# The first chunk's first layer in four quarters of 128 columns instead of two halves of 256

**Profile.** The page is one execution under the profiler, slowest core; times in us unless marked ns, Lnnn a source line. Parts: engine busy times, 40 slices in busy tenths (PEclk is TensorE's granted clock), DMA queues, the critical chain, the costliest instruction groups (busy, mean ns, idle before and its releaser), DMA issues. The chain is left out here.

```text
span 1137.9 us, 17493 instructions
## 1 busy us (share of the span) xinstructions
PE 1095.9 (96%) x4502; PEld 766.0 (67%) x4502; DVE 859.8 (76%) x1508; ACT 902.4 (79%) x3242; POOL 689.9 (61%) x612
## 2 busy tenths in 40 slices
PE   1899999999999999999999999999999999999999
PEld 0675666676767767676667866666676876667755
DVE  3596989788886578888786577878788567878960
ACT  1586688898886689898988589888888678889951
POOL 6888888876685447767585365858676522333320
PEclk9999899999999999999999999999999999999999
DMA  7746433334344333333344523233343523212020
GB/s 226 194 96 152 96 86 77 87 76 105 89 111 116 103 94 77 86 77 86 81 109 106 149 68 93 64 88 90 84 110 91 149 76 84 75 37 86 1 111 0
DMA packets 53495, 107.80 MB, mean 95 GB/s; under 512 B 11505, under 2 KB 25201, under 8 KB 52498
## 3 DMA queue, kind: packets, MB, share of 16 engines
q1 hardware_dynamic: 36994, 87.71, 29.2%
q10 hardware_dynamic: 8208, 16.86, 4.8%
q0 software_dynamic: 8192, 2.11, 2.2%
HBM read 102.44 MB, written 4.20 MB: 94 GB/s over the span
## 5 line engine op out<-in xcount | busy, mean ns | idle before, releaser
L532 ACT ACTIVATE batch_sb<-y_act_ps,x0t_sb 128x128 f32<-128x128 f32 x3040 | 812.3, 435 | 147.7 <-PE y_act_ps L869 140.4
L416 POOL TENSOR_TENSOR acc<-acc 128x768 f32<-128x768 f32 (+2 forms) x192 | 245.8, 1280 | 326.2 <-DVE acc L736 284.2
L709 DVE SCALAR_TENSOR_TENSOR batch_sb<-y_dve_ps,x0t_sb,batch_sb 128x128 f32<-128x128 f32 x1024 | 287.2, 343 | 189.9 <-PE y_dve_ps L869 186.5
L402 POOL DMA_INDIRECT xg<-in_table,rows_chunk x256 | 346.0, 1351 | 71.3 <-issue 64.0
L865 PE MATMUL y_act_ps<-w1h,x1h 128*128 128x512 f32 x768 | 350.6, 456 | 7.4 <-DVE x1l L651 3.2
L869 PE MATMUL y_act_ps<-w1h,x1l 128*128 128x512 f32 x768 | 301.9, 393 | 0.0
L867 PE MATMUL y_act_ps<-w1l,x1h 128*128 128x512 f32 x768 | 300.8, 392 | 0.0
L772 PE MATMUL acc<-z,w_sb 128*128 128x512 f32 x510 | 241.7, 594 | 1.6 <-DVE z L642 1.6
L736 DVE TENSOR_TENSOR acc<-acc,batch_sb 128x1536 f32<-128x1536 f32 x120 | 214.4, 1786 | 7.4 <-DVE batch_sb L709 0.6
L865 PEld LDWEIGHTS y_act_ps<-w1h,x1h 128*128 128x128 f32 x768 | 144.7, 188 | 76.8 <-ACT batch_sb L532 27.9
L867 PEld LDWEIGHTS y_act_ps<-w1l,x1h 128*128 128x128 f32 x768 | 145.1, 189 | 47.9 <-issue 24.2
(11 more groups left out here) (82 smaller groups left out, 619.8 us busy)
## 6 DMA issues: line engine op xcount, KB each, us to landing
xs<-x_scratch SPq DMA_DIRECT2D x256, 256.0 KB
w_sb<-in_w ACTq DMA_DIRECT2D x52, 256.0 KB, 3.5
g_sb<-in_w SPq DMA_DIRECT2D x2, 2048.0 KB, 12.8
xg<-in_table,rows_chunk POOLq DMA_INDIRECT x256, 5.4
x_scratch<-xg SPq DMA_DIRECT2D x64, 64.0 KB
xi<-x_scratch SPq DMA_DIRECT2D x30, 128.0 KB
xs<-x_scratch SPq DMA_DIRECT2D x30, 128.0 KB
batch_sb<-in_w ACTq DMA_DIRECT2D x3, 1024.0 KB, 7.0
```

What stands on the lines that cost most here:

```text
L402: nc.gpsimd.indirect_dma_start(out=xg[:, s, j * DIM:(j + 1) * DIM], out_offset=None, in_=table, in_offset=bass.IndirectOffsetOnAxis(ap=row ...
L416: nc.gpsimd.tensor_tensor(acc[:, par, 0:width, :], acc[:, par, 0:width, :], acc[:, par, width:2 * width, :], ALU.add).then_inc(folded, 1)
L532: last = nc.scalar.activation(batch_sb[:, b, i, n * H:(n + 1) * H], y_act_ps[i][:, n * H:(n + 1) * H], ACT.Copy, scale=scale_of(par, q, f))
L709: last = nc.vector.scalar_tensor_tensor(out=slot, in0=y_dve_ps[j % 2][:, n * H:(n + 1) * H], scalar=scale_of(par, q, f), in1=slot, op0=ALU ...
```

**Old kernel.**

| what | value |
|---|---|
| median of 3 runs | 1139.01 us (1136.37 to 1139.78) |
| time of the profiled execution | 1139.68 us |
| its span, first to last instruction | 1137.9 us |
| TensorE matmul busy | 1095.9 us (96%) |
| VectorE busy | 859.8 us (76%) |
| ScalarE busy | 902.4 us (79%) |
| GpSimd busy | 689.9 us (61%) |
| mean DMA rate over the span | 95 GB/s |
| mean granted TensorE clock | 0.997 of full speed |

**Reference program.**

```python
x_vec, outs = input, []                                  # input: 512 x 64 x 16, gathered from 64 tables
for W, b in params:                                      # three layers of 128 outputs
    z = jnp.einsum('bhd,bfd->bhfd', x_vec, input)
    B, h, f, d = z.shape
    z = z.reshape(B, h * f, d)
    x_vec = jnp.einsum('oc,bcd->bod', W, z) + b[None, :, None]
    outs.append(x_vec.sum(axis=2))
h = jnp.concatenate([jnp.concatenate(outs, axis=1), dense_ctx], axis=1)
h = jnp.maximum(h @ W_top1 + b_top1, 0.0)
h = jnp.maximum(h @ W_top2 + b_top2, 0.0)
y = h @ W_top3
```

**Change tried.** The first chunk's x1 is made in four quarters of 128 columns instead of two halves of 256. Each quarter has three items of 6, 6 and 5 shifts (a half had five, of 1, 4, 4, 4 and 4). Only the first quarter is made ahead of the units; the items of the others are used after units 5, 9, 11 (second), 18, 20, 23 (third) and 27, 30, 34 (fourth), and each is split one quarter ahead of its units. The load of the second half of `w1` is issued behind the first quarter's loads. VectorE's subtractions that make `w1l` now stand between the items instead of ahead of them. The second transpose of x0 moves to behind unit 8. The items of the second chunk's x1 come after nearly the same units as before (42 to 59 instead of 41 to 59). In the diff, removed blocks of more than four lines are cut to their first line; they stand in the kernel above.

```diff
-HALF = NC // 2
 HALF_GATHERS = GATHERS // 2
-HALF_ITEMS = 5
...
+PARTS = ((0, 6), (6, 12), (12, T0))
+PART_TILES = NC * QT // P
+QUARTER_ITEMS = NQ * len(PARTS)
+EXTRA = QUARTER_ITEMS - ITEMS
+QUARTER_RING = [k % ZRING for k in range(QUARTER_ITEMS)]
+
+
+FIRST_QUARTER_AFTER = {5: 3, 9: 4, 11: 5, 18: 6, 20: 7, 23: 8, 27: 9, 30: 10, 34: 11}
+FIRST_ITEM_AFTER = {42: 0, 45: 1, 46: 2, 49: 3, 50: 4, 53: 5, 54: 6, 57: 7, 59: 8}
 FIRST_W1_AFTER = {0: (5,), 1: (6, 7)}
-FIRST_MAKE_HALF_AFTER = {0: 7, 1: 8, 2: 9}
...
+FIRST_X0T_AFTER = 8
+FIRST_COPY_X0T_AFTER = 2
+FIRST_MAKE_QUARTER_AFTER = {0: (3,), 1: (4, 5), 3: (6, 7), 4: (8,), 5: (9,), 6: (10,), 7: (11,)}
+FIRST_MAKE_ITEM_AFTER = {9: (0,), 10: (1, 2), 11: (3, 4), 12: (5, 6), 13: (7, 8), 15: (9, 10, 11)}
+QUARTER_X1_AFTER = {2: 1, 5: 2, 8: 3}
+
+
+def part_tiles(k):
+
+    return list(range(*PARTS[k % len(PARTS)]))
...
-        half_ps = [acc0[:, 0:HALF], g_ps[:, 0:HALF]]
-        xs_half = xs[:].rearrange("p a b n -> p a (b n)").rearrange("p a (t n) -> p a t n", n=HALF)
-        z_half = z[:].rearrange("p a b n -> p a (b n)").rearrange("p a (t n) -> p a t n", n=HALF)
+        quarter_ps = [bank[:, q // 2 * P:(q // 2 + 1) * P] for q, bank in enumerate((acc0, g_ps, acc0, g_ps))]
+        xs_part = xs[:].rearrange("p a b n -> p a (b n)").rearrange("p a (t n) -> p a t n", n=P)
+        z_part = z[:].rearrange("p a b n -> p a (b n)").rearrange("p a (t n) -> p a t n", n=P)
...
-            def load_half(m):
...
+            def load_quarter(q):
+
+                if q < NQ - 1:
+                    sp.dma_start(xi[:, 0, q * P:(q + 1) * P], x0_first[q]).then_inc(xi_first_loaded[q], 16)
+                else:
+                    for s2 in range(2):
+                        sp.dma_start(xi[s2 * FIELDS:(s2 + 1) * FIELDS, 0, q * P:(q + 1) * P],
+                                     x0_first[q][0:FIELDS, :]).then_inc(xi_loaded[0], 16)
+                for k in range(q * len(PARTS), (q + 1) * len(PARTS)):
+                    tiles = part_tiles(k)
                     if k >= ZRING:
                         sp.wait_ge(z_ready, k - ZRING + 1)
                     for s2 in range(2):
-                        first = x0_first[m][T0 * s2 + tiles[0]:T0 * s2 + tiles[0] + FIELDS, :]
-                        src = bass.AP(first.tensor, first.offset, [[HALF, FIELDS], [1, len(tiles) * HALF]])
-                        sp.dma_start(xs_half[s2 * FIELDS:(s2 + 1) * FIELDS, HALF_RING[k], 0:len(tiles), :]
-                                     .rearrange("p t n -> p (t n)"), src).then_inc(xs_loaded[HALF_RING[k]], 16)
+                        first = x0_first[q][T0 * s2 + tiles[0]:T0 * s2 + tiles[0] + FIELDS, :]
+                        src = bass.AP(first.tensor, first.offset, [[P, FIELDS], [1, len(tiles) * P]])
+                        sp.dma_start(xs_part[s2 * FIELDS:(s2 + 1) * FIELDS, QUARTER_RING[k], 0:len(tiles), :]
+                                     .rearrange("p t n -> p (t n)"), src).then_inc(xs_loaded[QUARTER_RING[k]], 16)
 
             sp.wait_ge(gathered_first, 16 * HALF_GATHERS)
-            store_half(0, 0, x0_first)
+            store_quarter(0, 0, x0_first[0])
+            store_quarter(0, 1, x0_first[1])
             sp.wait_ge(x0_stored[0], 32)
-            load_half(0)
+            load_quarter(0)
             load_w1(1)
+            load_quarter(1)
             sp.dma_start(b1_sb[:], b1_row.to_broadcast([P, H])).then_inc(b1_loaded, 16)
             sp.wait_ge(gathered[0], slot_gathers(0, 1))
-            store_half(0, 1, x0_first)
+            store_quarter(0, 2, x0_first[2])
+            store_quarter(0, 3, x0_first[3])
             sp.wait_ge(x0_stored[0], 64)
-            load_half(1)
+            load_quarter(2)
+            load_quarter(3)
             store_x0(1, 1)
             load_chunk(0, 1, range(ZRING))
...
-            def make_half_x1(m, ready):
...
+            def make_quarter_x1(q):
+
+                act.wait_ge(z_used, (q + 1) * len(PARTS))
+                nc.scalar.activation(x1h[:, 0, q * P:(q + 1) * P], quarter_ps[q], ACT.Identity, bias=bias[:, 0:1])\
+                    .then_inc(x1_first_ready if q < NQ - 1 else x1_ready, 1)
 
             act.wait_ge(x0t_first_done, 1)
             nc.scalar.activation(x0t_sb[:, 0, 0, :], x0t_ps, ACT.Copy).then_inc(x0t_first_ready, 1)
-            make_half_x1(0, x1_first_ready)
+            make_quarter_x1(0)
             make_w1h(W1P // 2)
-            act.wait_ge(x0t_done, 1)
-            nc.scalar.activation(x0t_sb[:, 0, 1, :], x0t_ps, ACT.Copy).then_inc(x0t_ready, 1)
 
             def copy_g(g, c, q):
 
...
                     if k == 0:
                         for p in FIRST_W1_AFTER.get(j, ()):
                             make_w1h(p)
-                    if k == 0 and j == HALF_X1_AFTER - 1:
-                        make_half_x1(1, x1_ready)
+                    if k == 0 and j in QUARTER_X1_AFTER:
+                        make_quarter_x1(QUARTER_X1_AFTER[j])
+                    if k == 0 and j == FIRST_COPY_X0T_AFTER:
+                        act.wait_ge(x0t_done, 1)
+                        nc.scalar.activation(x0t_sb[:, 0, 1, :], x0t_ps, ACT.Copy).then_inc(x0t_ready, 1)
                     if k != NCHUNK - 1 and j == (FIRST_X1_AFTER if k == 0 else X1_AFTER):
...
-            def make_half_item(k):
...
+            def make_quarter_item(k):
+
+                q, s, tiles = k // len(PARTS), QUARTER_RING[k], len(part_tiles(k))
+                if k % len(PARTS) == 0:
+                    dve.wait_ge(xi_first_loaded[q] if q < NQ - 1 else xi_loaded[0], 16 if q < NQ - 1 else 32)
+                dve.wait_ge(xs_loaded[s], 32 * (k // ZRING + 1))
                 if k >= ZRING:
                     dve.wait_ge(z_used, k - ZRING + 1)
-                tiles = len(half_tiles(k))
...
+                nc.vector.tensor_tensor(z_part[:, s, 0:tiles, :],
+                                        xi[:, 0, q * P:(q + 1) * P].unsqueeze(1).to_broadcast([P, tiles, P]),
+                                        xs_part[:, s, 0:tiles, :], ALU.mult).then_inc(z_ready, 1)
+
+            def split_quarter_x1(q):
+
+                early = q < NQ - 1
+                dve.wait_ge(x1_first_ready if early else x1_ready, q + 1 if early else 1)
+                nc.vector.scalar_tensor_tensor(out=x1l[:, 0, q * P:(q + 1) * P], in0=quarter_ps[q], scalar=bias[:, 0:1],
+                                               in1=x1h[:, 0, q * P:(q + 1) * P].bitcast(F32),
+                                               op0=ALU.add, op1=ALU.subtract)\
+                    .then_inc(x1_first_split if early else x1_split, 1)
+                nc.vector.tensor_reduce(sums[:, 0, q * GPQ:(q + 1) * GPQ],
+                                        quarter_ps[q].rearrange("p (b d) -> p b d", d=DIM),
+                                        AX_X, ALU.add).then_inc(x1_first_summed if early else x1_summed, 1)
...
-            for p in range(W1P // 2):
...
+            make_w1l(0)
+            for k in range(len(PARTS)):
+                make_quarter_item(k)
+                make_w1l(k + 1)
+            split_quarter_x1(0)
             make_w1l(W1P // 2)
-            make_half_item(HALF_ITEMS)
-            make_half_item(HALF_ITEMS + 1)
+
             def make_bd(g, c, q):
 
                 par = (c - 1) % 2
...
                     q, b = j // PERQ, j % PERQ
                     if k == 0 and j == BATCHES // 2:
                         dve.wait_ge(x0t_ready, 1)
-                    if k == 0 and j == HALF_X1_AFTER:
-                        split_half_x1(1, x1_ready, x1_split, x1_summed)
+                    if k == 0 and j - 1 in QUARTER_X1_AFTER:
+                        split_quarter_x1(QUARTER_X1_AFTER[j - 1])
...
-                    if k == 0 and j in FIRST_MAKE_HALF_AFTER:
-                        make_half_item(FIRST_MAKE_HALF_AFTER[j])
                     if k == 0:
+                        for i in FIRST_MAKE_QUARTER_AFTER.get(j, ()):
+                            make_quarter_item(i)
...
-            def use_half_item(k):
-
+            def use_quarter_item(k):
+
+                q, r, tiles = k // len(PARTS), k % len(PARTS), part_tiles(k)
+                if r == 0 and q >= 2:
+                    pe.wait_ge(x1_first_summed, q - 1)
                 pe.wait_ge(z_ready, k + 1)
-                tiles = half_tiles(k)
-                m, r = k // HALF_ITEMS, k % HALF_ITEMS
                 for n, t in enumerate(tiles):
-                    mm = nc.tensor.matmul(half_ps[m], w0_sb[:, t, :],
-                                          z_half[:, HALF_RING[k], n, :], start=(r == 0),
-                                          stop=(r == HALF_ITEMS - 1 and n == len(tiles) - 1))
+                    mm = nc.tensor.matmul(quarter_ps[q], w0_sb[:, t, :], z_part[:, QUARTER_RING[k], n, :],
+                                          start=(t == 0), stop=(t == T0 - 1))
                 mm.then_inc(z_used, 1)
...
```

(47 more changed lines are left out.)

**Outcome.** Change in run time: +0.59%.

The change made the kernel slower: 1144.21 us median (1140.53 to 1149.15, 9 runs) against 1137.10 us before (1134.98 to 1139.89, 9 runs). The ratio is 1.0059 with a 95% interval of 1.0044 to 1.0074, that is about 7 us. The profiled execution of the changed kernel took 1141.96 us, less than its median, and that of before took 1139.68 us, more than its median, so the two traces show less of the difference than the runs do.

The account below looks back on a forecast made before the run. TensorE was taken to bound the kernel from the second chunk on, with GpSimd's second fold limiting the fill before; minus 6 us at the start plus 6 us of new wait gave about 0: 1138 us, range 1133 to 1142 us.

Parts of the forecast that it names:

- The first unit near 32 us, 5 to 7 us sooner.: At the kernel's start, quarter loads and an earlier `w1` let the first unit start near 32 us instead of 38.16 us.
- The sooner units only lengthen VectorE's wait from 4.5 to about 10 us.: At the first chunk's last quarter, VectorE's first sum still waits for GpSimd's second fold, about 10 us instead of 4.5.
- the 6 us of new wait: Before the second chunk, VectorE's added wait for the fold: plus 6 us, cancelling minus 6 us at the start.
- TensorE's x1 work stays about the same.: In the fill before the second chunk, TensorE's work on x1 was expected to change little; no size given.
- The fold as a wall at 110 us: Before the second chunk, GpSimd's second fold ends near 110 us again, as the change removes no gather or fold.
- The rival that the fold could end some 5 us earlier: GpSimd's gathers speed up with VectorE less crowded, giving 1134 us; faster by over 0.3% had chance 0.25.
- The slack of about 3 us: At the second chunk's start, 115.71 us, TensorE has already idled 3.17 us for x1's split on VectorE.
- The way to the other side: Before the second chunk, TensorE's idle clock and a delayed fold cost 4 us, 1143 us; slower by over 0.3%: 0.15.

**Why the prediction was wrong.**

**The outcome.** The forecast was 1138 us, no change. Measured was a loss of 7 us (ratio 1.0059, interval 1.0044 to 1.0074). The main cause is the order of work on VectorE in the first two batches: the items of the second quarter stand behind the `w1l` pieces, which wait for ScalarE's `w1h`. TensorE, whose order is fixed as well, stood idle 3.14 us at the item after unit 5 and 3.28 us at the item after unit 9, and its clock fell behind that. With nothing but those items put ahead of `w1l`, the changed kernel took 1136.9 us instead of 1144.2 us, its waits fell to 0.82 and 0.65 us, and the granted clock at 40 to 60 us was 1.00 instead of 0.87. The swap shows the cause. How its 7.3 us divide between the waits and the clock is not shown: the mean clock loss of the runs fell by 2.8 us of it, and in the kernel with only the item after unit 5 put ahead, one execution that kept a wait of 3.25 us but its full clock took 1135.8 us, while nine others took 1140.2 to 1146.3 us. A second, smaller cause is the new places of the second chunk's items: put into the kernel before by themselves, they cost 4.5 us (1141.3 us); undone in the changed kernel they gave back 2.3 us (1141.9 us), which is within the noise by itself. With both repaired the kernel took 1134.8 us, 0.29% under the kernel before.

**"The first unit near 32 us, 5 to 7 us sooner."** This was right: 30.76 us, 7.4 us sooner. The second half of `w1`, issued behind fewer bytes, came in earlier too (ScalarE starts on it at 31.31 us instead of 38.31 us), but not equally early in every execution: in two traces of kernels with the same start it was 34.07 and 34.66 us, and TensorE waited 2.40 and 3.27 us for ScalarE there.

**"The sooner units only lengthen VectorE's wait from 4.5 to about 10 us."** This is the step that failed: the 6 us of new wait that the sum sets against the 6 us gained. VectorE waited for the fold not 10 us but not at all, and the time went to TensorE's waits in front of it. The step carried the lead from unit 0 to the last quarter without walking through the units between. By unit 12 the lead was gone: 53.22 us against 53.42 us before. The row of the diff that says after which batch an item is made, set beside the row that says after which unit it is used, and the two loops in VectorE's batch (first `w1l`, then items), were enough to see that TensorE would stand at unit 5 until VectorE had finished batch 0 and one `w1l` piece. Before, the items for units 5 and 9 were made ahead of batch 0.

**"TensorE's x1 work stays about the same."** In sum it did (about 19 us of busy time in both kernels, at full clock), but its place did not. The kernel before did half of it ahead of the units, the changed one a quarter. Among the units there are now 102 small matmuls, in nine groups that took 1.27 to 1.60 us each at full clock, about 13 us, where there were 34 of double width, which took 0.70 + 1.99 + 3 x 1.89 = 8.4 us. So nearly 5 us of the sooner start were work put off, not saved. Even with both causes repaired, the first unit starts 7.0 us sooner and the second chunk only 1.5 us sooner (30.61 and 111.23 us against 37.63 and 112.72 us in the second trace of before); that trace also has the wait of 3.27 us for ScalarE, so not all of the loss is work put off.

**The fold as a wall at 110 us.** The argument was that GpSimd's work up to the second fold is fixed, so its end is fixed too. The end was at 101.59 us in the changed kernel, at 101.2 to 105.7 us in five variants, and at 107.16 us in a second trace of the kernel before itself. The 110.15 us and the 4.50 us of wait behind it were values of one execution, which at 1139.68 us was slower than the median of its kernel. The gathers were not of fixed length either: in the traces one issue takes GpSimd 0.94 us at the shortest and up to 5.8 us. The rival that the fold could end some 5 us earlier, which was to give 1134 us, thus had the fold right (8.6 us earlier) and the time wrong, since what VectorE adds behind the fold was late by then. Why the fold came that much earlier is not shown. The wall exists, but it stands nearer: with both causes repaired VectorE waited 0.99 us for that fold. The slack of about 3 us that the forecast saw at the second chunk was hardly there: in the second trace of before TensorE waits 0.2 us at that point.

**The way to the other side.** The forecast's strongest rival was that longer idle time of TensorE before the second chunk costs clock and that VectorE's work delays the fold, 1143 us in all. Idle time and clock did play a part and the number was nearly right, but by luck: the idle time and the half clock came at 35 to 52 us, the clock over 100 to 120 us was 1.00, and the fold came earlier, not later. The places of the second chunk's items, called nearly unchanged, were not priced at all. In both kernels VectorE makes the item that is used after unit 45 behind its share of unit 43. Before, TensorE used another item in between (1.88 us), and the next was ready in time; at the new places only two units lie between, and TensorE waits 1.03 us there and 1.0 to 1.2 us at each of three later items placed alike.

**What to carry to other kernels.**

Where every engine has a fixed order, a sooner start is worth what is left of it at the next point where two orders meet: follow the lead unit by unit, and ask for each item what stands ahead of it on the engine that makes it, and what that in turn waits for. Put what the busiest engine waits for next ahead of what it needs later; here this swap of two loops was worth 7 us. Where an engine makes items between other work, let the busiest engine have one finished item to use while the next is being made: in this kernel such places were worth about 4 us. Before a wait of one trace is used as slack or as a wall, take a second trace or look whether the profiled execution lies at the median: this one's 4.50 us was 0.98 us the next time.

**What the runs showed of the hardware.**

- Whether an idle time of about 3 us costs TensorE its clock differs between executions of one program. With one wait of 3.25 us left, one execution kept a clock of 1.00 and took 1135.8 us; nine others had mean clocks of 0.993 to 0.998 and took 1140.2 to 1146.3 us. In the changed kernel, none of 9 runs had a mean clock of 1.000 and the mean loss was 4.4 us; with its two long waits cut below 1 us, 7 of 12 runs had 1.000. A shorter idle time can do it too: in the kernel before with the new places, TensorE idled 2.57 us ahead of 102.13 us, and the granted clock was 1.00 over 101 to 102 us and 0.50 over 103 to 106 us. At the lower level, 1.2 GHz, 12 of the small matmuls took 2.93 us against 1.60 us at 2.4 GHz. The Trainium skill, in "TensorE: Matmul & The Clock Gate", part 1, says that the engine's clock is gated to the lower of its two levels behind idle time and that the number of matmuls at the lower level varies from run to run of the same kernel. The traces here agree: in the changed kernel the granted clock went from 1.00 to 0.50 at about 38 us, behind idle time since 35.44 us, and in the execution with the wait of 3.25 us it stayed at 1.00.
- VectorE's multiplications and GpSimd's folds slow each other. Two multiplications of 128 x 1024 took 4.70 us beside three steps of a fold that took 5.16 us, and 2.35 us elsewhere; the same three steps took 3.45 us at 106.47 us of the changed kernel, where VectorE was busy 0.89 of 5 us. The Trainium skill's "GPSIMD Engine Reference", section 1, "Specifications", says that GpSimd shares its interfaces to the on-chip memory SBUF with VectorE and contends with VectorE's instructions that have two inputs there, as these multiplications do. The traces agree in direction and give the size here, a factor of 2.0 for VectorE and 1.5 for GpSimd.
